# Nine of sixteen scale trials ahead of the attention, a one-pass rotary embedding, and rounding on VectorE

## The diff under test

The search in the attention begins at trial 9 instead of trial 8, and a search unit lies four steps after the place it had; the eight units of trial 8 are in `block_ab`. The rope writes its products with the cosine and with the sine in one VectorE instruction, and GpSimd swaps the halves as it adds. The buffer `vc` of context values is shared by both blocks, is cleared and filled by DMA at the end of `block_ab`, and also serves as staging memory there. `deq_round` is issued by VectorE instead of GpSimd. Some waits are left out, and the order of calls around the attention's start and end and in `block_ab` differs.

```diff
# block_ab, sync
+            sp.wait_ge(piece_lo, len(PIECES))
+            sp.wait_ge(kv_act, len(UNITS))
+            sp.wait_ge(kv_dve, len(UNITS))
+            sp.wait_ge(read_out, NB)
+            sp.wait_ge(half_set, 2)
+            for half in range(2):
+                sp.dma_start(vc[(1 - half) * T:(2 - half) * T, half].rearrange("k z b (e g) d -> k (z b e) (g d)", e=2),
+                             zero[(1 - half) * T:(2 - half) * T].unsqueeze(1).to_broadcast([T, 4 * NB, NG * HD // 2])
+                             ).then_inc(sb["vc_set"], 16)
+                for z, src in enumerate((vf_hi, vf_lo)):
+                    for odd in range(2):
+                        sp.dma_start(vc[half * T:(half + 1) * T, half, z].rearrange("k (r b) g d -> k b r (g d)", b=2)[:, odd],
+                                     src[odd * T:(odd + 1) * T].rearrange("k r g d -> k r (g d)")
+                                     ).then_inc(sb["vc_ready"], 16)
# block_cd
-        find = Search(nc, sb, sem, "c", NB)
+        find = Search(nc, sb, sem, "c", 9)
-        EARLY, LOADED = 8, STEPS - 4
+        EARLY, LOADED = 4, STEPS - 4
# tensor: project_q, project_kv, score
-                part(pe, q_squared, m)
-                part(pe, kv_act, m)
-                pe.wait_ge(xq_lo, unit_at(g, b, 1) + 1)
-                for t in range(TT):
-                    pe.wait_ge(k_moved[t], 16 * (NG * b + g + 1))
+                if h % REP == 0:
+                    pe.wait_ge(xq_lo, unit_at(g, b, 1) + 1)
+                    for t in range(TT):
+                        pe.wait_ge(k_moved[t], 16 * (NG * b + g + 1))
# scalar: square_k, turn_q, values
-                part(act, q_scaled, m - 1)
-                part(act, scored, head(B - 1, 2 * g + 2, 0))
-                part(act, wo_done, NP * b + j - 1)
# gpsimd: rotate_q (turned_k alike)
-                nc.gpsimd.tensor_tensor(rot[:, t, 0:REP], rc[:, 0:REP], rs[:, 0:REP], ALU.add
+                nc.gpsimd.tensor_tensor(halves(rot[:, t, 0:REP]), halves(roped[:, 0, 0:REP]),
+                                        halves(roped[:, 1, 0:REP])[:, :, ::-1, :], ALU.add
# gpsimd, now issued by vector with dve in place of pool
-            def deq_round(q):
-                pool.wait_ge(deq_in, q + 1)
-                part(pool, deq_done, q - 1)
-                nc.gpsimd.tensor_scalar(tick[:, q % 2], unit[:, q % 2], MAGIC, MAGIC - QMAX, ALU.add, ALU.max
-                                        ).then_inc(deq_near, 1)
-                pool.wait_ge(deq_near, 2 * q + 1)
-                nc.gpsimd.tensor_scalar(whole[:, q % 2], tick[:, q % 2], MAGIC + QMAX, -MAGIC, ALU.min, ALU.add
-                                        ).then_inc(deq_near, 1)
# vector
-                cosw = sb["cosw"][:, kv, t].unsqueeze(1).to_broadcast([P, heads, HD])
-                nc.vector.tensor_tensor(rc[:, to], src, cosw, ALU.mult)
-
-                swapped = src.rearrange("p r (h d) -> p r h d", h=2)[:, :, ::-1, :]
-                sinw = sb["sinw"][:, kv, t].rearrange("p (a h d) -> p a h d", a=1, h=2
-                                                      ).to_broadcast([P, heads, 2, HD // 2])
-                return nc.vector.tensor_tensor(rs[:, to].rearrange("p r (h d) -> p r h d", h=2), swapped, sinw,
+
+                w = sb["ropew"][:, :, kv, t].unsqueeze(2).to_broadcast([P, 2, heads, HD])
+                return nc.vector.tensor_tensor(roped[:, :, to], src.unsqueeze(1).to_broadcast([P, 2, heads, HD]), w,
                                                ALU.mult)
-            nc.vector.memset(vc[T:P, 0], 0.0).then_inc(vc_set, 1)
-            nc.vector.memset(vc[0:T, 1], 0.0).then_inc(vc_set, 1)
```

More of the change, by code:

```diff
@@ L603, in _ @@
+            up(4, 3)
             down(4, 1)
+            turn(1, 6)
+            ctx_kv(4)
             up(5, 0)
+            down(4, 2)
             up(5, 1)
-            down(4, 2)
             down(4, 3)
[L608 to L611, removed]
             piece_rest(12)
             piece_rest(13)
+            up(5, 2)
+            down(5, 0)
+            piece_rest(14)
+            turn_kt(4)
+            up(5, 3)
+            down(5, 1)
@@ L643, in _ @@
             turn(2, 2)
             up(7, 2)
+            up(7, 3)
+            down(7, 0)
+            turn(2, 3)
+            down(7, 1)
+            down(7, 2)
+            piece_rest(20)
+            turn(2, 4)
+            piece_rest(21)
             piece_rest(22)
+            turn_kt(6)
             piece_rest(23)
-            up(7, 3)
+            down(7, 3)
+            ctx_kv(7)
+            turn(2, 5)
             piece_rest(24)
-            down(7, 0)
-            turn_kt(5)
-            down(7, 1)
@@ L902, in _ @@
+            find_square(11)
+            find_round(13)
+            find_square(12)
             gelu_high(3, 1)
[L903 to L911, removed]
+            find_round(14)
+            find_round(15)
             gelu(3, 2)
-            find_round(14)
+            ctx_squares(2)
@@ L970, in _ @@
-            gelu_high(5, 2)
-            gelu(5, 3)
-            turn(1, 6)
-            gelu_high(5, 3)
-            find_square(30)
-            find_square(31)
-            find_round(33)
+            find_round(33)
+            piece_low(14)
+            kt_high(4)
+            gelu_high(6, 0)
+            gelu(6, 1)
+            piece_low(15)
+            find_square(30)
+            find_round(34)
+            gelu_high(6, 1)
+            piece_low(16)
+            ctx_squares(5)
+            gelu(6, 2)
@@ L977, in _ @@
+            find_square(31)
+            find_round(35)
+            piece_low(17)
+            turn(1, 7)
+            gelu_high(6, 2)
+            gelu(6, 3)
+            turn(2, 0)
+            piece_low(18)
             find_square(32)
-            find_round(34)
-            piece_low(12)
-            find_round(35)
-            piece_low(13)
             find_round(36)
+            find_round(37)
+            piece_low(19)
+            gelu_high(6, 3)
+            kt_high(5)
+            turn(2, 1)
@@ L1011, in _ @@
-            kt_high(3)
-            find_square(39)
+            find_round(43)
             find_square(40)
-            find_round(43)
             find_round(44)
-            ctx_squares(4)
+            gelu_high(7, 2)
+            gelu(7, 3)
+            turn(2, 3)
+            gelu_high(7, 3)
+            piece_high(20)
+            piece_high(21)
+            piece_high(22)
+            piece_high(23)
+            piece_low(20)
+            turn(2, 4)
             find_square(41)
             find_round(45)
-            gelu(7, 0)
@@ L1091, in _ @@
             find_square(60)
-            find_round(62)
             find_round(63)
+            find_round(64)
+            find_round(65)
             find_square(61)
+            find_round(66)
             find_square(62)
+            find_round(67)
             find_square(63)
+            find_square(64)
+            find_square(65)
+            find_round(68)
+            find_round(69)
+            find_square(66)
+            find_square(67)
+            find_round(70)
+            find_round(71)
@@ L1098, in _ @@
+            find_square(68)
+            find_square(69)
+            find_square(70)
+            find_square(71)
         @block.gpsimd
@@ L1554, in _ @@
-            find_total(26)
-            gelu_low(5, 1)
             find_distance(29)
+            gelu_low(5, 3)
+            stat(2, 1)
+            stat(2, 2)
             find_total(27)
+            kt_low(4)
+            find_distance(30)
+            stat(2, 3)
+            gelu_low(6, 0)
             find_total(28)
-            find_distance(30)
+            gelu_low(6, 1)
             find_distance(31)
+            ctx_rest(5)
+            ffn_add(5)
+            stat(2, 4)
             find_total(29)
-            attn_add(7)
+            find_total(30)
@@ L1667, in _ @@
             find_total(61)
+            find_distance(64)
             find_total(62)
+            find_distance(65)
             find_total(63)
-            kt_low(7)
-            turn(2, 7)
+            find_total(64)
+            find_distance(66)
+            find_distance(67)
+            find_total(65)
+            find_total(66)
+            find_distance(68)
+            find_distance(69)
+            find_total(67)
+            find_total(68)
+            find_distance(70)
+            find_distance(71)
+            find_total(69)
+            find_total(70)
+            find_total(71)
 def raw_weights(sb):
@@ L2018, in _ @@
             finish(50)
             project_q(60)
+            project_kv(59)
+            values(52)
+            finish(51)
+            score(56, 0)
+            project_q(61)
+            turn_q(59)
+            project_kv(60)
+            values(53)
+            finish(52)
             score(56, 1)
-            values(53)
-            turn_q(59)
+            project_q(62)
+            values(54)
             score(57, 0)
-            finish(51)
```

(143 more changed lines are left out.)

1384 lines of the change are left out of this document (573 added, 811 removed).

## The program it belongs to

```python
def rotate_half(x):
    x1, x2 = jnp.split(x, 2, axis=-1)
    return jnp.concatenate([-x2, x1], axis=-1)
q = q * cos + rotate_half(q) * sin
k = k * cos + rotate_half(k) * sin
...
scores = jnp.einsum('blhd,bmhd->bhlm', q, k_full) * scale + mask
probs = jax.nn.softmax(scores, axis=-1)
out = jnp.einsum('bhlm,bmhd->blhd', probs, v_full)
...
for s in SHRINKS:                       # 16 values, blocks of 64 weights
    scale = base * jnp.asarray(s, dtype=w.dtype)
    deq = jnp.clip(jnp.round(wb / scale), -QMAX, QMAX) * scale
    err = jnp.sum((deq - wb) ** 2, axis=-1, keepdims=True)
    upd = err < best_err
    best_err = jnp.where(upd, err, best_err)
    best_scale = jnp.where(upd, scale, best_scale)
deq = jnp.clip(jnp.round(wb / best_scale), -QMAX, QMAX) * best_scale
```

## Where the time went without the edit

| what | value |
|---|---|
| time before, median of 3 runs | 892.83 us (891.16 to 894.59) |
| the profiled execution | 888.71 us, span 886.9 us |
| busy: TensorE, VectorE, ScalarE, GpSimd | 723.6, 776.1, 715.0, 496.6 us |
| search, VectorE distance (L105), 128 times | 709 ns each |
| search, VectorE total (L118), 128 times | 674 ns each |
| GpSimd sum of the rope's two products (L2446), 64 times | 1272 ns each |
| granted TensorE clock, mean | 0.922 |

### Profiler output for the unedited kernel

How to read it: one execution, slowest core, us unless ns; L and a number is a source line. 1 busy time by engine, 2 the same in 40 slices (tenths; PEclk the granted TensorE clock), 3 DMA queues, 4 the chain that set the end, 5 groups by cost and what they waited for, 6 DMA issues and landing times. The chain is left out here.

```text
span 886.9 us, 19482 instructions
## 1 busy us (share of the span) xinstructions
PE 723.6 (82%) x5915; PEld 519.3 (59%) x5980; DVE 776.1 (88%) x1794; ACT 715.0 (81%) x2233; POOL 496.6 (56%) x887
## 2 busy tenths in 40 slices
PE   2774796688627799999999999999997977767997
PEld 2333574455314577777777777777775756443765
DVE  4799889888898999999999999999998998645654
ACT  2562799999957999999999999999998966633442
POOL 5632550265438666666666666666657578987300
PEclk9685896899758999999999999999999999988999
DMA  9412000002041454454445445444453344500001
GB/s 252 161 48 95 1 1 1 1 6 91 0 86 19 72 82 82 81 84 86 78 89 84 82 86 78 90 78 87 82 77 75 67 84 107 96 1 1 24 25 48
DMA packets 171559, 59.68 MB, mean 67 GB/s; under 512 B 155584, under 2 KB 169152, under 8 KB 171200
## 3 DMA queue, kind: packets, MB, share of 16 engines
q1 hardware_dynamic: 168528, 55.68, 31.8%
q10 hardware_dynamic: 2928, 2.75, 1.1%
HBM read 16.46 MB, written 2.10 MB: 21 GB/s over the span
## 5 line engine op out<-in xcount | busy, mean ns | idle before, releaser
L2188 ACT ACTIVATE c_p_s<-c_p_s,c_nbias,c_qrms 128x192 f32<-128x192 f32 (+1 forms) x256 | 207.5, 1077 | 7.8 <-POOL c_nbias L2511 7.8
L2201 ACT ACTIVATE c_parts<-c_p_s,c_rinv 128x192 bf16<-128x192 f32 (+1 forms) x256 | 160.3, 1007 | 5.7 <-DVE c_rinv L2728 5.6
L2188 ACT ACTIVATION_READ_ACCUMULATOR c_p_s<-c_p_s,c_nbias,c_qrms 128x1 f32 x256 | 162.4, 742 | 0.0
L112 ACT ACTIVATE off<-off,back 128x512 f32<-128x512 f32 x128 | 128.8, 1033 | 5.1 <-DVE off L105 5.0
L98 ACT ACTIVATE near<-mag,fifteen 128x512 uint8<-128x512 f32 x128 | 127.8, 1023 | 2.2 <-PEq L137 2.2
L2160 ACT ACTIVATE c_junk<-c_p_q 128x128 bf16<-128x128 f32 x256 | 103.0, 837 | 10.6 <-PE c_p_q L1838 10.6
L2737 DVE SCALAR_TENSOR_TENSOR c_parts<-c_p_s,c_rinv,c_parts 128x192 bf16<-128x192 f32 (+1 forms) x256 | 111.2, 479 | 0.1
L2511 POOL TENSOR_TENSOR c_nbias<-c_smax,c_qrms 128x2 f32<-128x2 f32 x128 | 27.9, 218 | 129.2 <-DVE c_smax L2719 128.9
L1887 PE MATMUL c_p_s<-c_kT,c_qT_hi 128*128 128x128 bf16 (+1 forms) x512 | 99.4, 246 | 0.0
L2160 ACT ACTIVATION_READ_ACCUMULATOR c_junk<-c_p_q 128x1 f32 x256 | 96.9, 765 | 0.0
L2719 DVE TENSOR_REDUCE c_smax<-c_p_s 128x1 f32<-128x192 f32 (+1 forms) x256 | 95.9, 418 | 0.5 <-PE c_p_s L1887 0.5
(11 more groups left out here) (260 smaller groups left out, 2765.3 us busy)
## 6 DMA issues: line engine op xcount, KB each, us to landing
X<-in_x ACTq DMA_DIRECT2D x4, 512.0 KB, 11.4
a_stage_f<-in_wq SPq DMA_DIRECT2D x1, 2048.0 KB, 7.6
a_stage_f<-in_wo SPq DMA_DIRECT2D x1, 2048.0 KB, 8.2
c_pT<-c_parts SPq DMA_TRANSPOSE x128, 3.3
out<-X SPq DMA_DIRECT2D x8, 256.0 KB, 2.5
a_stage_f<-in_up SPq DMA_DIRECT2D x2, 512.0 KB, 8.8
a_stage_f<-in_down SPq DMA_DIRECT2D x2, 512.0 KB, 12.8
mag<-in_w_fc SPq DMA_DIRECT2D x1, 1024.0 KB, 15.2
```

Of the source, the lines that this page charges most:

```text
L112: self.nc.scalar.activation(self.off(n), self.off(n), ACT.Square, bias=self.sb["back"][:, x:x + 1], scale=float(SHRINKS[x])).then_inc(self ...
L2188: last = nc.scalar.activation(s, s, ACT.Exp, bias=nbias[:, n % 4, t:t + 1], scale=qrms[:, 2 * j + i, t:t + 1], accum_out=rsum[:, n % 4, t: ...
L2201: last = nc.scalar.activation(parts[:, j % 2, i, at], p_s[n % 3][:, at], ACT.Copy, scale=rinv[:, n % 4, t:t + 1])
```

## Measured

The edit saved 2.9% of the run time.

The changed kernel takes 866.5 us (864.52 to 867.28, 4 runs) beside 892.0 us for the kernel before on the same chip: a ratio of 0.9709, interval 0.9677 to 0.9741, or 26 us. The forecast was 870 us. Its profiled execution has a span of 862.7 us, against 886.9 us.

What follows compares the result with a forecast made beforehand. It took VectorE and ScalarE together to bind the attention's steady part, and TensorE's own work to limit the last stretch's gain. Sum: 892.8 - 6 - 18 - 7 + 9 = 870.8 us, predicted 870, range 855 to 885.

Steps and rivals of the forecast that it cites:

- The last stretch: From 740 us on: rounding leaving GpSimd (32 us over eight pieces) and the search ending four units earlier save 18 us.
- The steady part: Attention's steady units: one-pass rope and fewer waits save both binding engines about 0.1 us each, 6 us over 56.
- The first part: Ahead of the attention: eight more search units, each 0.77 us on VectorE plus a like reduction, 9 us longer.
- the seam: At the attention's start: two 3.47 us clears leave VectorE, four search units leave the pipeline's filling, 7 us less.
- The rival: First part grows 12 us, rounding on VectorE delays last heads equally, steady unit stays 7.1 us: about 898 us; slower 0.04.

## Afterwards

### Why the prediction came out near, and which of its terms did not

The main cause of the 26 us is that the rounding of the eight weight pieces left GpSimd. With it put back on GpSimd the changed kernel took 890.2 us against 889.6 us of the kernel before, so all of the gain was gone; with it alone moved to VectorE the kernel before fell to 873.5 us. The cost on GpSimd was 1932 and 1929 ns a pass when put back; on VectorE the median of the first pass is 628 ns, and passes of 418 to 430 ns occur. The last heads were held up in two ways. VectorE waited for the rounded weights with the heads' own work behind them in its queue: 20.0 us from 740 to 798 us in the kernel before, 13.6 of them ahead of the last addition. And the softmax biases stood behind the rounding in GpSimd's queue: ScalarE waited 4.2 us for them in the kernel before. With the rounding put back on GpSimd in the changed kernel the waits are 15.6 and 15.2 us, and about half of the latter goes back to VectorE's wait. How the 24 us that this move is worth there divide between the two ways no run shows.

- **The last stretch, forecast at 18 us.** The cause was right, the rounding on GpSimd holding up the last heads, and the term too small: the traces show 24 us, 7.5 between the sixth and the last addition of the attention and 16.6 behind the last, up to 7 of it perhaps by a TensorE clock of 1.00 where it was 0.85 and 0.91. Of the two ways in which the heads were held up the forecast named only the smaller, the biases, and not VectorE's own wait, 13.6 us ahead of the last addition. The sixteen passes cost VectorE 11.8 us from 740 to 798 us, where the forecast had 6 to 10. The forecast gave one sum for the rounding and the earlier end of the search, and passed over two things. The second group's layer norm runs 53 us earlier; put back, that costs 0.67 points of the time before (871.1 us). The normalisation on GpSimd takes 701 ns instead of 1380 since it adds the negated mean where it subtracted the mean; put back, that costs 0.85 points (870.6 us). These sizes do not add up: rounding 2.8, search split 0.96, layer norm 0.67 and the form 0.85 make 5.3 points, while the change is 2.9 in all. So the parts, taken out one at a time, cost more than all of them together.
- **The steady part, forecast at 6 us less.** This step failed, and the part of it that failed is ScalarE's share. It took VectorE and ScalarE to bind together and expected both to gain about 0.1 us a unit, VectorE from the one-pass rope and ScalarE from three waits fewer. VectorE did get its 0.13 us: it fell from 100.00 to 99.40 us busy of 100. ScalarE got nothing from the waits left out, stayed at 100.00 and kept the unit: eight units take 58.42 us in the changed kernel and 58.43 before. With ScalarE's squares of the search cut to an eighth the unit fell from 7.30 to 7.14 us, with VectorE at 100.00 again. If VectorE is what sets these 7.14 us, it needed 0.13 us more, about 7.27 us a unit, in the kernel before, an estimate, so that the two engines did stand about level there. The unit itself was misread: 7.1 us from a count of 14 in 100 us, where the distance of the additions gives 7.30.
- **The first part, forecast at 9 us more, and the seam, at 7 less.** Both held in the main. With trial 8 taken out again the attention's first projection starts 8.3 us earlier. In the changed kernel it comes 7.0 us later than before (262.5 against 255.5 us; in other pairs of executions on one chip it is 8 to 9 us) and the first attention output at the same time (305.63 against 305.79 us), so the filling of the pipeline became 7.2 us shorter. The four search units taken out of it are 1.4 us of that; that the clears are the rest is argued, not shown. By the sum this pair cost 2 us; it cost nothing.
- **The rival, 898 us if the rounding held up VectorE as it had GpSimd.** It did not: from 740 to 780 us VectorE is busy 36.88 of 40 us and TensorE still rose from 25.57 to 31.62. Another of its conditions came true, that ScalarE keeps its work and the steady unit its length.

That the sum of 870.8 us came so near the measured 866.5 us is in part luck: a term of 6 us that was not there and a last stretch that gave 6 us more than forecast cancel. Of the 4 us left, 2 are the first part and the seam, 0.8 a lower time of the kernel before (892.0 instead of 892.8 us), and the rest lies between the medians and the profiled executions.

The Trainium skill bears on the cause in GPSIMD Engine Reference, section 4.1 Engine selection: elementwise work belongs on VectorE rather than on GpSimd, which it calls about twice as slow for two inputs and roughly at line rate for one. The trace agrees with the advice; for this one-input pass it shows 1932 ns on GpSimd against 418 ns at the shortest and 628 ns in the median on VectorE, so the measurement decides against the second half.

The early layer norm was a loss in the one kernel for a reason that its trace shows. With the rounding moved and the layer norm early, the kernel before took 880.8 us instead of 873.5: GpSimd stood still for 6.77 us until TensorE had emptied the buffer of the normalised values, then normalised for 5.06 us, and ScalarE waited 6.70 us for the bias behind it. In the changed kernel the same step does not wait and takes 2.17 us.

What stays open is how much of the remainder is the order of the other calls in the drain, the attention's last part. Leaving eight search units out of it changed nothing in that held-up kernel (880.2 against 880.8 us), while putting eight back into the changed kernel, with the choice of the scales later, cost 0.96 points.

### What to carry to other kernels

Before moving work, ask what stands behind it in the same queue. A slow engine at half load can still set the end if its results are waited for by a queue that also carries the urgent work, as VectorE's did here for 13.6 us, or if small results that others need, here biases of 0.2 us, are queued behind passes of 1.9 us. Where several engines show 100% busy, measure a unit by the distance of one repeated instruction, and find the binding engine by taking work from one alone; a saving on the other gives nothing as long as the first keeps its work. And when a change has several parts, test each alone and each undone, as the early layer norm was a loss of 7 us in one kernel and a gain of 5 to 6 us in another. Before a call is moved ahead, look at what it waits for: what stands behind it in the queue waits with it, here a bias for 6.77 us and then the 5.06 us of the call itself.

### What the runs showed of the hardware

GpSimd's two-step pass over 128x256 floats takes a median of 558 ns with an addition and 1222 ns with a subtraction as its first step (1224 ns where only this form was put back in the changed kernel). The operands have the same sizes; the mean comes from a small tile of its own in the one case and from the tile of the statistics in the other, and which of the two the difference is due to was not tried apart.

VectorE's rounding pass over 128x512 floats is fast or slow by what GpSimd does. Timeline of VectorE in the changed kernel:

```profile
744.21 0.43 DVE L2845 TENSOR_SCALAR mag<-mag 128x512 f32<-128x512 f32 x1
744.55 0.42 DVE L2842 TENSOR_SCALAR mag<-mag 128x512 f32<-128x512 f32 x1
...
746.74 1.52 DVE L2842 TENSOR_SCALAR mag<-mag 128x512 f32<-128x512 f32 x1
748.29 1.37 DVE L2845 TENSOR_SCALAR mag<-mag 128x512 f32<-128x512 f32 x1
```

and of GpSimd in the same time:

```profile
743.92 0.31 POOL L2555 TENSOR_TENSOR c_nbias<-c_smax,c_qrms 128x2 f32<-128x2 f32 x1 [3.77 <-DVE c_smax L2743]
746.71 1.26 POOL L2577 TENSOR_TENSOR off<-mag,xT_hi 128x512 f32<-128x512 f32 x1 [2.49 <-DVE mag L2851]
748.05 1.32 POOL L2580 TENSOR_TENSOR err<-xT_hi,off 128x512 f32<-128x512 f32 x1
```

With GpSimd idle a pass takes 0.42 us. The pass at 746.74 us began 0.03 us after a GpSimd instruction of 1.26 us and took 1.52 us, where that one's rest and its own 0.42 make 1.65; the next took 1.37 us behind the second, where they make 1.50. The Trainium skill, page SBUF — State Buffer, section Who interferes with whom, says that the two engines share a pair of ports, that one instruction holds it whole, and that `tensor_scalar` on VectorE can ask for it; the trace agrees, with these numbers.
